# A decoder layer on one core: each engine's turn written out flat, and the experts' look-ups by pairs

## The chip, the cores and the metric

One core of a Trainium2 chip runs the whole program. The metric is device time in microseconds; lower is better. The engines work off their own queues in order and meet at semaphores: TensorE (PE, and PEld for its weight loads), VectorE (DVE), ScalarE (ACT), GpSimd (POOL) and SyncE (SP), which issues most DMAs.

## What is computed

A decoder layer on 8 batches of 256 tokens, 256 wide, in fp32. Three sublayers follow one another, each added to its input and normalised:

```python
x = _layernorm(x + mamba(x))               # a state-space scan: 512 channels, 16 states, 256 steps
x = _layernorm(x + attention_block(x, c))  # attention over the context, a 1024-wide FFN, two inner norms
x = _layernorm(x + experts(x))             # 8 of 160 experts per token, and one shared expert
# mamba, per step:  h = h * exp(d_t * A) + d_t * u_t * b_t ;  y = sum_n h_n * c_t,n
# experts:          routed = sum_e combine[t, e] * (silu(x @ w_gate[e]) @ w_down[e])
```

## The kernel before

The **front** does everything up to the routing. It runs turns, one for each batch. In turn `s` the scan of batch `s` is worked off in 16 tiles of 128 channels by 4 states by 256 steps. For each tile ScalarE makes the `decay` (exponentials, into PSUM), GpSimd the `inflow` (a product, three buffers ahead of the scan at most), VectorE does the `scan` (L1568) and the `outflow` (L1575, the product with c), and TensorE's `sum_` (L1048) adds the four states up in PSUM; after four tiles VectorE's `y` (L1581, L1584) takes the sum. Between the tiles lie the steps of other batches: the projections and the softplus of batch `s + 1` (`in_proj`, `conv_`, `x_proj`, `dt_proj`; `softplus`, `delta`, `delta_u` on VectorE, L1550 to L1561), the output projection and attention of `s - 1` (`out_proj`, `ln0`, `x1T`, `q_`, `scores`, `softmax`, `pT`, `merge`, `ln1`), the FFN and norms of `s - 2` (`x2aT`, `ffn1`, `ffn2`, `ln2`, `ln3`, `x2T`, `router`, `shared`) and the routing of `s - 3` (on VectorE `router` L1641, `shared`, `choose`, `lanes` L1690, `shared_out`, `weigh`, `address`; `rank` on TensorE, L1195 to L1199). GpSimd scatters each token's row to its eight experts' lists in DRAM (L502), eight of a batch's sixteen scatters in one turn and eight in the next.

The order is written by hand. Each engine has a function `turn(s, p)` with a loop over the 16 tiles `t`, in which a step stands at a tile number and at a place in the loop's body. Where an engine's queue waits for a semaphore, all that stands behind it waits too. A normalisation goes through three engines: moments on VectorE, `ln_root` on GpSimd, `normalise` on ScalarE. `scan` tells GpSimd of its start (`scan_go`), and `inflow` waits for that.

A **tail** finishes the last batches. Then come the **experts**: 27 turns of 8 blocks of 128 rows. For each block SP loads the rows (`tokens`) and the expert's weights (`weights`); TensorE transposes the rows (`turned`, L2103), VectorE copies them out of PSUM (L2251), TensorE does the up product (L2112), ScalarE the silu, TensorE the down product (L2119), ScalarE weighs it (`weighted`, L2151), and GpSimd scatters the result to the tokens' places (L2084). VectorE's `look_up` (L2260 to L2268) finds in the rows each token's weight and place, for four blocks (QUAD) at once, ahead of their copies. The **closing sum** adds the eight results of each token and normalises.

Of the kernel before, what the change touches and what calls it, by code (L numbers as in the profile page):

```python
# [11 lines left out]
ALU = mybir.AluOpType  # L12
AX = mybir.AxisListType

P = 128
NB, T, D = 8, 256, 256
# [33 lines left out]
QUAD = 4  # L50
NEAR = 11 * P
# [28 lines left out]
def decoder_kernel(nc, a, out):  # L80
    ctx = ExitStack()
    with ctx:
# [226 lines left out]
        EARLY = {3: 3, 4: 4, 6: 6, 7: 7, 8: 8, 9: 9, 10: 10, 11: 11, 12: 12, 13: 13, 14: 14}  # L309
# [106 lines left out]
        def front_gpsimd(pool):  # L416
# [93 lines left out]
            SOON = {9: 2, 11: 2, 12: 3, 15: 1}  # L510
            LATER = {1: 1, 2: 1, 3: 2, 5: 4}
            NSOON = sum(SOON.values())

            def turn(s, p):
                for t in range(NTAU):
                    b, bp, tl = tile_at(s, p, t + LEAD_I)
                    a_ = EARLY.get(t) if s == L7 else t
                    if a_ == 13 and exists(s - 1):
                        ln_root(s - 1, 1)
                    if t == 12 and exists(s - 2):  # L520
                        ln2_affine(s - 2, p)
                    if exists(b):
                        inflow(b, bp, tl)
                    if exists(s - 4) and s <= NB:
                        for i in range(LATER.get(t, 0)):
                            scatter(s - 4, p, NSOON + sum(LATER.get(n, 0) for n in range(t)) + i)
                    if exists(s - 3) and s < NB:
                        for i in range(SOON.get(t, 0)):
                            scatter(s - 3, 1 - p, sum(SOON.get(n, 0) for n in range(t)) + i)
                    if exists(s - 1):  # L530
                        if a_ == 4:
                            ln_root(s - 1, 0)
                        elif a_ == 6:
                            base_twice(s - 1)
                        elif a_ == 7:
                            base_x1(s - 1, 1 - p)
                        elif a_ == 8:
                            x1_offset(s - 1, 1 - p)
                        elif a_ == 14:
                            ln1_affine(s - 1)  # L540
                    if exists(s - 2):
                        if t == 0:
                            base2_(s - 2)
                        elif t == 11:
                            ln_root(s - 2, 2)
                        elif t == 12:
                            ln_root(s - 2, 3)
                    if t == 15 and s == 2:
                        pool.wait_ge(blank.sem, blank.at(4, 0))
                    if exists(s - 4) and t == 8:  # L550
                        settle(s - 4)
# [49 lines left out]
        def front_scalar(act):  # L601
# [188 lines left out]
            AHEAD = {(-1, 14): 2, (-1, 15): 3}  # L790

            def turn(s, p):
                for t in range(NTAU):
                    if t == 4 and 0 <= s < 3:
                        clear_near(s)
                    if t == 8 and s == 2:
                        clear_rest()
                    b, bp, tl = tile_at(s, p, t + LEAD_A)
                    if (s, t) in AHEAD:
                        decay(0, 0, AHEAD[s, t])  # L800
                    elif exists(b) and (b > 0 or tl > 3):
                        decay(b, bp, tl)
                    if s == 0:
                        if t == 6:
                            turned_out()
                        elif t == 8:
                            vo_out()
                    if exists(s - 3) and t == 1:
                        chosen_exp(s - 3)
                    if exists(s - 2):  # L810
                        if t == 15:
                            if s < L7:
                                shared(s - 2)
                        elif t == 2:
                            copy_out(s - 2, x2aT_f, QF, fT, x2aT_c)
                        elif 3 <= t < 6:
                            ffn1(s - 2, t - 3)
                    if exists(s + 1) and s >= 0:
                        if t == 0:
                            conv_out(s + 1, 1 - p, 1)  # L820
                        elif t in (1, 2):
                            z_in(s + 1, 1 - p, t - 1)
                        elif t == 4:
                            gates(s + 1, 1 - p)
                    a_ = EARLY.get(t) if s == L7 else t
                    if exists(s - 1):
                        if a_ == 4:
                            normalise(s - 1, 0, x1[1 - p])
                        elif a_ == 6:
                            copy_out(s - 1, x1T_f, QA, aT, x1T_c)  # L830
                    if exists(s + 1) and s >= 0:
                        if t == 6:
                            x_proj(s + 1, 1 - p)
                        elif t in (7, 8):
# [1608 lines left out]
```

## Time and profile before

| | us |
|---|---|
| median of three runs (1199.25 to 1204.76) | 1199.99 |
| the profiled execution | 1205.28 |
| its span in the trace | 1203.5 |
| the first scan starts | 43.4 |
| the front's last outflow ends | 732 |
| the experts, from the last scatters of the tail to their own last | 838 to 1138 |

Times in the rows are microseconds from the span's start. In a timeline a row has the start, the duration, the engine, the line, the operation, what it writes and reads, and in brackets how long the engine had been idle and what ended it. In a list of waits a row has who waited for whom, the total, how often, and the longest.

### The profile page before, as it was taken

To read this page: it belongs to the slowest core of one execution; us is meant where nothing else is said; L and a number is where in the kernel's file an instruction comes from.
4 is the path that set the end of the run, shared out by engine and by line. 5 is a ranking of instruction groups with operands and counts; after the bars stand their busy time and mean duration, and the time that the engine had idled before them with its cause. 6 is when DMAs were issued, how large, how long until landed. Compare 5 with 4: busy or idle time off the path is not lost. (4 is left out here: it accounts for less than half of the span.)

```text
span 1203.5 us, 17423 instructions
## 1 busy us (share of the span) xinstructions
PE 970.5 (81%) x4918; PEld 812.5 (68%) x4918; DVE 829.9 (69%) x1429; ACT 644.6 (54%) x1565; POOL 752.1 (62%) x648
## 2 busy tenths in 40 slices
PE   6688788998978988987985879931888988889576
PEld 5467666877867866876874768831777877778454
DVE  0669888788987987987989997672344444444166
ACT  4667674774764764774774444320555555556300
POOL 0444556556677877877779776563677767777500
PEclk9698999998998998997996999975999999999799
DMA  7373834634105205205105111236889888988497
GB/s 232 147 248 97 262 94 141 218 120 149 37 26 166 70 20 173 70 20 172 62 20 180 61 43 44 86 109 191 255 269 294 264 256 273 297 271 259 144 379 278
DMA packets 118461, 195.48 MB, mean 162 GB/s; under 512 B 17685, under 2 KB 83379, under 8 KB 115923
## 3 DMA queue, kind: packets, MB, share of 16 engines
q1 hardware_dynamic: 79890, 134.54, 35.7%
q0 software_dynamic: 16512, 35.19, 8.0%
q10 hardware_dynamic: 21952, 24.51, 6.4%
q8 instruction: 44, 0.72, 0.2%
q14 instruction: 63, 0.51, 0.2%
HBM read 155.21 MB, written 75.64 MB: 192 GB/s over the span
## 5 line engine op out<-in xcount | busy, mean ns | idle before, releaser
L449 POOL TENSOR_TENSOR inf_all<-bc_all,du 128x1024 f32<-128x1024 f32 x128 | 305.8, 2393 | 207.1 <-DVEq L1566 126.5
L1568 DVE TENSOR_TENSOR_SCAN DA<-DA,inf_all 128x1024 f32<-128x1024 f32 x128 | 296.8, 2319 | 24.0 <-ACT DA L676 20.8
L2084 POOL DMA_INDIRECT yp_dram<-u,sz x216 | 212.7, 985 | 97.1 <-issue 47.2
L1048 PE MATMUL Y<-hb_all,ident 128*128 128x256 f32 x1024 | 248.0, 394 | 13.7 <-DVE u L1584 10.7
L1048 PEld LDWEIGHTS Y<-hb_all,ident 128*128 128x128 f32 x1024 | 200.3, 198 | 50.0 <-DVE u L1584 15.1
L676 ACT ACTIVATE DA<-dl,a_neg 128x255 f32<-128x255 f32 x512 | 212.0, 462 | 0.2
L2112 PE MATMUL DA<-sz,hb_all 128*128 128x128 f32 x864 | 140.4, 287 | 41.6 <-DVE sz L2251 38.7
L1575 DVE TENSOR_TENSOR hb_all<-DA,bc_all 128x1024 f32<-128x1024 f32 x128 | 156.3, 1221 | 9.3 <-DVE DA L1568 0.5
L2112 PEld LDWEIGHTS DA<-sz,hb_all 128*128 128x128 f32 x864 | 117.6, 197 | 51.2 <-DVE sz L2251 47.9
L2119 PE MATMUL DA<-hb_all,sz 128*128 128x256 f32 x432 | 132.9, 391 | 0.0
L2151 ACT ACTIVATE u<-DA,sz 128x256 f32<-128x256 f32 x216 | 102.6, 475 | 48.1 <-PE DA L2119 47.7
L2144 ACT ACTIVATE sz<-DA 128x128 f32<-128x128 f32 x216 | 60.0, 278 | 107.0 <-PE DA L2112 83.7
L502 POOL DMA_INDIRECT xe_dram<-x2e,ad_i x80 | 86.1, 1077 | 19.1 <-issue 17.7
L2251 DVE COPY sz<-PB 128x256 f32<-128x256 f32 x108 | 45.7, 424 | 56.4 <-PE PB L2103 55.2
L1012 PE MATMUL PB<-xt,w_in 128*128 128x256 f32 x224 | 64.6, 439 | 22.3 <-DMA xt<-in_xT 9.5
L2251 DVE COPY sz<-QA 128x256 f32<-128x256 f32 x108 | 45.5, 421 | 49.8 <-PE QA L2103 48.9
L1012 PEld LDWEIGHTS PB<-xt,w_in 128*128 128x128 f32 x224 | 46.8, 219 | 36.4 <-DMA xt<-in_xT 9.9
L2103 PE MATMUL PB<-ident,inf_all 128*128 128x128 f32 x216 | 42.8, 281 | 34.4 <-DMA inf_all<-xe_dram 34.4
L2119 PEld LDWEIGHTS DA<-hb_all,sz 128*128 128x128 f32 x432 | 67.9, 198 | 0.3 <-ACT sz L2144 0.3
L2103 PEld LDWEIGHTS PB<-ident,inf_all 128*128 128x128 f32 x216 | 31.2, 145 | 45.9 <-DMA inf_all<-xe_dram 34.8
L673 ACT ACTIVATE DA<-zeros 128x4 f32<-128x4 f32 x128 | 22.0, 172 | 68.2 <-DVE hb_all L1575 64.5
L2260 DVE TENSOR_TENSOR sz<-inf_all,bc_all 128x32 f32<-128x32 f32 x54 | 10.4, 193 | 63.9 <-DMA inf_all<-xe_dram 51.8
(453 smaller groups left out, 1622.5 us busy)
## 6 DMA issues: line engine op xcount, KB each, us to landing
hb_all<-in_w_moe SPq DMA_DIRECT2D x216, 256.0 KB
bc_all<-bc_dram SPq DMA_DIRECT2D x32, 1024.0 KB, 5.9
inf_all<-xe_dram SPq DMA_DIRECT2D x216, 140.0 KB
bc_all<-yp_dram SPq DMA_DIRECT2D x16, 1024.0 KB, 6.1
xe_dram<-zeros ACTq DMA_DIRECT2D x2, 7420.0 KB, 24.8
xe_dram<-zeros ACTq DMA_DIRECT2D x1, 7560.0 KB, 26.1
yp_dram<-u,sz POOLq DMA_INDIRECT x216
xt<-in_xT SPq DMA_DIRECT2D x8, 256.0 KB, 3.6
```

The source lines that it names most:

```text
L449: g.tensor_tensor(inf[(b * NTAU + t) % NI][:, :, :], bc[gr][:, 0, :, :], du[p][:, c, :].unsqueeze(1).to_broadcast([P, SG, T]), ALU.mult).t ...
L502: g.indirect_dma_start(xe_dram, bass.IndirectOffsetOnAxis(ap=ad_i[b % 2][:, q, k:k + 1], axis=0), x2e[p][:, q, :].bitcast(I32), None).then ...
L676: ins = s.activation(da[:, n, 1:T], dl[p][:, c, 1:T], ACT.Exp, scale=a_neg[:, c, st:st + 1])
L1012: ins = mm(pair(PB)[:, i, :], w_in[:, k, c * P:(c + 1) * P], xt[:, k, :], start=k == 0, stop=k == KD - 1)
L1048: ins = mm(Y[:, 0:T], ident[:, :], hb[t % NH][:, n, :], start=gr == 0 and n == 0, stop=gr == NG - 1 and n == SG - 1, skip_group_check=True)
L1568: v.tensor_tensor_scan(da[:, :], da[:, :], inf[(b * NTAU + t) % NI][:, :, :].rearrange("p n t -> p (n t)"), 0.0, ALU.mult, ALU.add).then_i ...
L1575: v.tensor_tensor(hb[t % NH][:, :, :], states(DA[t % NDA]), bc[t % NG][:, 1, :, :], ALU.mult).then_inc(outflow_d.sem, 1)
L2084: g.indirect_dma_start(yp_dram, bass.IndirectOffsetOnAxis(ap=pid[:, half * UNROLL + s_:half * UNROLL + s_ + 1], axis=0), ys[s_][:, :], Non ...
L2112: ins = mm(UP[s_ % 2][:, 0:P], wt[s_][:, k * INTER:(k + 1) * INTER], xgT[s_ % 2][:, k, :], start=k == 0, stop=k == KD - 1)
L2119: mm(DN[s_ % 2][:, 0:D], h1[s_ % 2][:, :], wt[s_][:, KD * INTER:], start=True, stop=True).then_inc(dn_f.sem, 1)
L2151: s.activation(ys[s_][:, :], DN[s_ % 2][:, 0:D], ACT.Identity, scale=both[:, s_, 0:1]).then_inc(dn_c.sem, 1)
L2251: v.tensor_copy(xgT[s_ % 2][:, :, :], XT[s_ % 2][:, 0:KD * P].rearrange("p (k t) -> p k t", k=KD)).then_inc(xgT_c.sem, 1)
```

## The change

In the front, the loops over tiles are taken away: each engine's `turn` is one list of steps in order, with the scan's tiles written out among them. The steps are the same; their places change. VectorE reads the router and the shared expert ahead of scan 0 instead of behind it, `y` of the last four tiles of the batch before behind scan 1, `lanes` behind scan 3, `ln0` behind scan 4, `softmax` behind scan 9, `delta` and then `ln2` ahead of scan 12. TensorE does `conv_` and `shared` of the turn's end ahead of the last sum and the router, and `shared` gets a wait for the copy of x2T, which the router's used to cover. GpSimd's scatters and roots and ScalarE's copies move too. In the experts a look-up takes two blocks (PAIR) and stands behind their copies; the rows' buffers are released by the look-up instead of the copy.

```diff
@@ VectorE's turn
-                for t in range(NTAU):
-                    if exists(s):
-                        scan(s, t)
...
+                if exists(s - 3):
+                    router(s - 3)
+                    shared(s - 3)
+                if exists(s):
+                    scan(s, 0)
+                if exists(s - 3):
+                    shared_out(s - 3, 1 - p)
+                if exists(s):
+                    outflow(s, 0)
+                if exists(s - 3):
+                    choose(s - 3, key)
+                if exists(s):
+                    scan(s, 1)
+                if exists(s - 1):
+                    y(s - 1, 1 - p, 3)
...
+                    scan(s, 3)
+                if exists(s - 3):
+                    lanes(s - 3)
+                if exists(s):
+                    outflow(s, 3)
+                    scan(s, 4)
+                if exists(s - 1):
+                    ln0(s - 1, 1 - p)
...
+                    scan(s, 9)
+                if exists(s - 1):
+                    softmax(s - 1)
...
+                    outflow(s, 11)
+                if exists(s + 1):
+                    softplus(s + 1, 1 - p)
+                    softplus_max(s + 1, 1 - p)
+                    delta(s + 1, 1 - p)
+                if exists(s - 2):
+                    ln2(s - 2, p)
+                if exists(s):
+                    scan(s, 12)
+                    v_(s)
+                    outflow(s, 12)
+                if exists(s + 1):
+                    delta_u(s + 1, 1 - p)
+                if exists(s - 2):
+                    ln3(s - 2, p)
+                if exists(s - 1):
+                    ln1(s - 1)
@@ TensorE's turn, its start and its end
+                if exists(s - 1):
+                    sum_(s - 1, 14)
+                if exists(s - 3):
+                    shared_out(s - 3)
+                if exists(s + 1) and s >= 0:
+                    conv_(s + 1, 1)
+                if exists(s - 1):
+                    sum_(s - 1, 15)
+                if exists(s + 1) and s >= 0:
+                    in_proj(s + 1, 2)
+                if exists(s - 3):
+                    rank(s - 3)
+                if exists(s):
+                    sum_(s, 0)
...
+                    sum_(s, 12)
+                if exists(s - 2):
+                    x2T(s - 2, p)
+                if exists(s + 2) and s > -2:
+                    conv_(s + 2, 0)
+                if exists(s - 2) and s < L7:
+                    shared(s - 2)
+                if exists(s):
+                    sum_(s, 13)
+                if exists(s - 2):
+                    router(s - 2)
             def shared(b):
+                pe.wait_ge(x2T_c.sem, x2T_c.at(b, 1))
                 if exists(b + 1):
@@ ScalarE's turn, parts
+                if exists(s + 1) and s >= 0:
+                    z_in(s + 1, 1 - p, 0)
+                if exists(s):
+                    decay(s, p, 4)
...
+                    dt_proj(s + 1, 1 - p, 1)
+                    softplus(s + 1, 1 - p)
+                if exists(s - 1):
+                    softmax(s - 1)
+                if exists(s):
+                    decay(s, p, 11)
@@ GpSimd's turn, parts
+                    inflow(s, p, 9)
+                if exists(s - 4):
+                    settle(s - 4)
+                if exists(s - 3):
+                    scatter(s - 3, 1 - p, 0)
+                    scatter(s - 3, 1 - p, 1)
+                if exists(s - 1):
+                    base_twice(s - 1)
+                if exists(s - 3):
+                    scatter(s - 3, 1 - p, 2)
+                if exists(s):
+                    inflow(s, p, 10)
...
+                if exists(s - 2):
+                    ln_root(s - 2, 3)
+                if exists(s - 1):
+                    ln_root(s - 1, 1)
+                if exists(s):
+                    inflow(s, p, 14)
@@ the experts
             def tokens(i, s_, r):
-                if xgT_c.at(i - 1, s_ + 1, True):
-                    sp.wait_ge(xgT_c.sem, xgT_c.at(i - 1, s_ + 1))
+                if gt_d.at(i - 1, s_ // PAIR + 1, True):
+                    sp.wait_ge(gt_d.sem, gt_d.at(i - 1, s_ // PAIR + 1))
...
             def look_up(i, h, half):
-                lo, hi = h * QUAD, (h + 1) * QUAD
-                at = bass.ds(i * UNROLL + lo, QUAD)
+                lo, hi = h * PAIR, (h + 1) * PAIR
+                at = bass.ds(i * UNROLL + lo, PAIR)
...
             def body(i):
                 for s_ in range(UNROLL):
-                    if s_ % QUAD == 0:
-                        look_up(i, s_ // QUAD, i % 2)
                     turned(i, s_)
+                    if s_ % PAIR == PAIR - 1:
+                        look_up(i, s_ // PAIR, i % 2)
```

## Rows read from the trace of the kernel before

**Rows 1.** Busy time by stretch: a steady turn, the last batch's tail, the experts.
```profile
core 0: us, PE busy (x) PEld busy (x) DVE busy (x) ACT busy (x) POOL busy (x), PEclk, DMA share, GB/s
465.40:556.80 91.40, 80.33 (x363) 67.18 (x363) 80.27 (x98) 56.60 (x133) 69.51 (x56) 0.93 0.25 87
732.00:838.00 106.00, 60.45 (x355) 51.88 (x354) 58.99 (x250) 30.10 (x71) 59.34 (x60) 0.82 0.35 118
838.00:1138.00 300.00, 256.50 (x1724) 223.61 (x1723) 124.89 (x426) 163.81 (x433) 212.71 (x216) 0.96 0.83 256
```
**Rows 2.** Page, costliest groups: the scan and the outflow, mean ns behind the comma.
```profile
L1568 DVE TENSOR_TENSOR_SCAN DA<-DA,inf_all 128x1024 f32<-128x1024 f32 x128 | 296.8, 2319 | 24.0 <-ACT DA L676 20.8
L1575 DVE TENSOR_TENSOR hb_all<-DA,bc_all 128x1024 f32<-128x1024 f32 x128 | 156.3, 1221 | 9.3 <-DVE DA L1568 0.5
```
**Rows 3.** VectorE's waits in the steady turn from 465.4 to 556.8 us.
```profile
DVE cum L1690 <- PE QF L1199: 4.4, 1, 4.4
DVE Y L1581 <- PE Y L1048: 2.1, 2, 1.9
DVE nmx L1610 <- PE QA L1085: 1.5, 1, 1.5
DVE x2e L1629 <- PE QF L1161: 0.8, 1, 0.8
```
**Rows 4.** GpSimd's timeline: the experts' scatters, the first and the last.
```profile
842.39 1.00 POOL L2084 DMA_INDIRECT yp_dram<-u,sz  x1 [14.94 <-ACT u L2151]
...
1136.30 0.99 POOL L2084 DMA_INDIRECT yp_dram<-u,sz  x1 [0.30 <-issue]
```
**Rows 5.** Page, costliest groups: the experts' scatters, idle time before them last.
```profile
L2084 POOL DMA_INDIRECT yp_dram<-u,sz x216 | 212.7, 985 | 97.1 <-issue 47.2
```
**Rows 6.** Waits of VectorE and TensorE in the experts, 838 to 1138 us.
```profile
DVE sz L2260 <- DMA inf_all<-xe_dram: 41.5, 33, 3.2
...
PE DA L2112 <- DVE sz L2251: 38.7, 36, 2.7
```
**Rows 7.** VectorE's waits over the whole execution, those of the front.
```profile
DVE DA L1568 <- ACT DA L676: 20.8, 10, 12.5
DVE cum L1690 <- PE QF L1199: 17.2, 4, 4.4
...
DVE Y L1581 <- PE Y L1048: 11.2, 11, 2.7
DVE nmx L1610 <- PE QA L1085: 11.1, 6, 3.8
...
DVE x L1604 <- PE QA L1060: 7.1, 3, 3.2
...
DVE x2e L1629 <- PE QF L1161: 4.0, 5, 0.8
```
**Rows 8.** ScalarE's timeline in the first turn: the two copies of z.
```profile
65.16 0.60 ACT L625 ACTIVATE sz<-PB 128x512 f32<-128x512 f32 x1 [2.08 <-PE PB L1012]
67.84 0.60 ACT L625 ACTIVATE sz<-PB 128x512 f32<-128x512 f32 x1 [2.08 <-PE PB L1012]
```
**Rows 9.** TensorE's timeline in that steady turn: before x2T, x2T, behind it.
```profile
536.29 1.97 PE L1012 MATMUL PB<-xt,w_in 128*128 128x256 f32 x8 [0.34 <-DVE vv L1590]
548.02 1.11 PE L1066 MATMUL QF<-ident,x2e 128*128 128x128 f32 x4 [9.77 <-ACT x2e L720]
548.93 3.62 PE L1012 MATMUL PB<-xt,w_in 128*128 128x256 f32 x8
```
**Rows 10.** Timeline: `delta_u` in a steady turn; cast, scan, GpSimd's step in turn 7.
```profile
538.43 3.25 DVE L1561 TENSOR_TENSOR du<-dl,u 128x1024 f32<-128x1024 f32 x1
...
681.36 3.81 DVE L1706 CAST ad_i<-ad_f 128x16 int32<-128x16 f32 x1
681.45 5.84 DVE L1568 TENSOR_TENSOR_SCAN DA<-DA,inf_all 128x1024 f32<-128x1024 f32 x1
...
684.10 1.04 POOL L469 TENSOR_TENSOR x2a<-x2a 128x512 f32<-128x512 f32 x1
```

More of the change, by code:

```diff
@@ L50 @@
 QUAD = 4
+PAIR = 2
 NEAR = 11 * P
@@ L509, in front_gpsimd @@
             pool.sem_inc(settled.sem, 1)
-            SOON = {9: 2, 11: 2, 12: 3, 15: 1}
-            LATER = {1: 1, 2: 1, 3: 2, 5: 4}
-            NSOON = sum(SOON.values())
+            NSOON = 8
             def turn(s, p):
-                for t in range(NTAU):
[L516 to L551, printed above, removed]
@@ new lines, in turn @@
+                if exists(s - 2):
+                    normalise(s - 2, 2, x2[p])
+                if exists(s + 2) and s > -2:
+                    x_in(s + 2, 0)
+                if s == -1:
+                    decay(0, 0, 2)
+                if exists(s):
+                    decay(s, p, 14)
+                if exists(s - 2):
+                    normalise(s - 2, 3, x2[p])
+                if exists(s + 2) and s > -2:
+                    x_in(s + 2, 1)
+                if s == -1:
+                    decay(0, 0, 3)
@@ new lines, in turn @@
+                if exists(s - 1):
+                    normalise(s - 1, 1, x2a)
+                if exists(s):
+                    decay(s, p, 15)
+                if exists(s - 2):
+                    copy_out(s - 2, x2T_f, QF, fT, x2T_c)
+                if exists(s + 1) and s >= 0:
+                    decay(s + 1, 1 - p, 0)
+                if exists(s + 2) and s > -2:
+                    conv_out(s + 2, p, 0)
+                if exists(s - 2) and s < L7:
+                    shared(s - 2)
@@ new lines, in turn @@
+                if exists(s - 1):
+                    out_proj(s - 1, 1 - p)
+                if exists(s + 1) and s >= 0:
+                    in_proj(s + 1, 3)
+                if exists(s):
+                    sum_(s, 1)
+                if exists(s - 2):
+                    x2aT(s - 2)
+                if exists(s):
+                    sum_(s, 2)
+                if exists(s - 2):
+                    ffn1(s - 2, 0)
+                if exists(s):
+                    sum_(s, 3)
+                if exists(s + 1) and s >= 0:
+                    x_proj(s + 1, 1 - p)
@@ new lines, in turn @@
+                if exists(s - 3):
+                    weigh(s - 3, x2e[1 - p], key)
+                    address(s - 3)
+                if exists(s):
+                    scan(s, 6)
+                    outflow(s, 6)
+                    scan(s, 7)
+                    outflow(s, 7)
+                    scan(s, 8)
+                    outflow(s, 8)
+                    scan(s, 9)
+                if exists(s - 1):
+                    softmax(s - 1)
+                if exists(s):
+                    outflow(s, 9)
+                    scan(s, 10)
+                    y(s, p, 1)
+                    outflow(s, 10)
+                    scan(s, 11)
+                    outflow(s, 11)
@@ L1796, in ln0_last @@
+                if exists(s - 1):
+                    ln1(s - 1)
+                if exists(s):
+                    y(s, p, 2)
+                    scan(s, 13)
+                    outflow(s, 13)
+                    scan(s, 14)
+                    outflow(s, 14)
+                    scan(s, 15)
+                    outflow(s, 15)
             def ln0_last():
```

381 lines of the change are left out of this document (189 added, 192 removed).

## The prediction, made blind

> **What bounds the kernel now.** I read the stretches first, then VectorE's waits, then the queue of the engine that is busiest in each stretch. The front (eight batches, one turn each) takes the first 732 us, the last batch's tail 106, the experts 300, the closing sum the rest. In a steady turn of 91.4 us VectorE is busy 80.3, TensorE 80.3, GpSimd 69.5 and ScalarE 56.6 [rows 1]. VectorE works off a chain that no other engine can shorten: 16 tiles, each a scan of 2.32 and an outflow of 1.22 us [rows 2], and the small steps between them. Its idle time in that turn is 11.1 us, and 8.8 of that are four named waits [rows 3]: the reader should see that all four are for TensorE, which was late because of where its own queue put the work, not because it is full. Without them the turn is 91.4 - 8.8 = 82.6 us on VectorE. TensorE's own floor is its busy 80.3, so it is only some 2 us behind as the next to be late, and GpSimd is 13 us behind.
>
> In the experts the order is another. GpSimd issues 216 indirect scatters, each 0.99 us with 0.30 before it [rows 4]: 216 x 1.29 = 278 us out of the 294.9 from the first (842.4) to the end of the last (1137.3). Its idle time there is 97.1 us [rows 5]; less the first wait (14.9) and 215 x 0.30 = 64.5, what is left to win is 17.7 us. VectorE waits 41.5 us for four blocks' rows at its look-ups, with the copies queued behind them, and TensorE waits 38.7 us for those copies [rows 6], so most of that is not on the path: GpSimd's queue covers it.
>
> **The front, part by part.** The change writes out each engine's queue for a turn. No instruction is added or taken out of the front; the one new wait is `shared` for x2T_c on TensorE. So the sum goes by VectorE's waits over the whole front [rows 7], each against how far its step moves.
> - `lanes` (17.2 us in 4 waits, longest 4.4): goes from behind scan 1 to behind scan 3, two tiles or 7.1 us later [rows 2], while `rank` keeps its place behind `in_proj` 2 on TensorE. TensorE's x2aT, queued for `lanes`, gets it at about the time it did before, since the 4.4 us wait is gone. All 17.2 go.
> - `y` of the batch before (11.2 in 11 waits): goes from ahead of scan 1 to behind it, 2.3 us later, against 1.9 in a steady turn [rows 3]. 8 go; the waits of the other `y`s and the one in the tail stay.
> - `softmax` (11.1): behind scan 9 instead of ahead of it, 2.3 us later, against 1.5 in a steady turn and 3.8 once. 9 go.
> - `ln0` (7.1): behind scan 4 instead of ahead of it. 6 go.
> - `ln2` (4.0): to behind `delta`, some 7 us later. 4 go.
> - Scans that wait for ScalarE's decay (20.8): 12.5 of it is one wait in the first turn, where decay 4 stood behind the second copy of z. That copy ended 2.7 us after the first [rows 8], and decay 4 now stands between them: 2.7 go. Of the other 8.3 I take 5, since the decays now stand ahead of copies and exponentials that wait for TensorE.
> Sum: 17.2 + 8 + 9 + 6 + 4 + 7.7 = 52 us.
>
> What is late next: I laid one steady turn end to end for the queues, with the durations that the turn from 465.4 on shows. VectorE's turn closes at 81 to 83 us. Four places have under 0.7 us to spare: inflow 10 (on GpSimd behind seven scatters, two inflows and `base_twice`), decay 11 (on ScalarE behind softplus and softmax), inflow 14 (behind `ln_root` 1, which waits for `ln1`), and the router of the batch, which VectorE now reads ahead of scan 0 and which TensorE issues last, behind conv, `shared` and sum 13. The new wait of `shared` for x2T_c holds back just these two, sum 13 and the router, and through them the next turn's first scan. TensorE waits 9.8 us for x2T now, and the eight matmuls after it take 3.62 us instead of 1.97 at the lower of its two clocks (1.2 against 2.4 GHz) [rows 9]; in the new order conv and `shared` come after it too, so if x2T were as late again they and the router would be late by some 4 us a turn. In my walk x2T's chain (`ln3`, `ln_root`, `normalise`) ends before TensorE gets there, as `ln3` no longer waits behind `delta_u`'s stall and only two scatters precede `ln_root`. ScalarE's `chosen_exp` moves some 10 us later, still ahead of `weigh` in tile 5, which waits for it. For these margins I charge 1 us a turn, 8 us (bounds: nothing, or 27 us if half of the sum comes back). Front: -52 + 8 = -44 us.
>
> VectorE's steps from SBUF to SBUF are the unknown: `delta_u` took 3.25 us beside GpSimd's inflow, and in turn 7 a cast of 16 columns took 3.81 and the scan behind it 5.84 instead of 2.29, until GpSimd was through with two steps of its own [rows 10]. The new order moves them against each other. It gains at most 2.0 us in each turn and 3.6 in the last, or loses as much per caught step; I take nothing, the mean of ends that lie on both sides. The Trainium skill, SBUF — State Buffer, section "SBUF: two separate sides", says that VectorE and GpSimd share one pair of ports as an exclusive lock: who starts first holds it for the whole instruction, and the other stands still. The rows agree: scan and cast went on when GpSimd's second step, begun at 684.10, was through [rows 10]. By that rule the time would depend on who comes first at five steps a turn, and it is the rival below that ends slower.
>
> **The experts.** The look-up of four blocks stood ahead of their copies; now each pair has one behind its copies. That is 54 more look-ups of four instructions, some 0.85 us each, 46 us of VectorE, which is busy 125 of the 300 us there [rows 1]: hidden in idle time, and behind a copy rather than ahead of it. If that cover failed, each would hold a copy up by 0.85 us. On SP a block's rows now wait for the pair's look-up instead of the copy, about 2 us later, and the weights of the same block are queued behind that; those wait for a later event (the down product) anyway. The fourth block's rows used to be wanted three blocks early, 3 x 1.29 = 3.9 us; the longest wait for rows was 3.2 us [rows 6], so it should be gone. Then GpSimd's issue alone sets the stage. Of the 17.7 us I take 11.5 (the rest stays for the first turns' and DMAs' own lateness), and the first scatter comes 1.5 us earlier, as the first copies wait no longer for four blocks: -13 us. Bounds: 0 and -19.
>
> **Sum.** -44 - 13 = -57. The profiled execution took 1205.28 us (span 1203.5 and 1.8 around it): 1148.3. It stands 5.3 us above the median of the three timed runs (1199.99), so the forecast is 1143 us.
>
> **Rivals.**
> - *The waits move on to TensorE.* It is 2 us behind VectorE per turn [rows 1], in order, and every tile's sum must pass through it. If half of the front's sum comes back, and the experts give 10: 1205.3 - 26 - 10 - 5.3 = 1164 us. For it: the four narrow margins. Against: its 9.8 us wait is slack, and the slow matmuls behind it are part of its 80.3.
> - *The look-ups don't do what they are for.* GpSimd's issue is the bound and its 17.7 us are the DMAs' (busy 0.83 of that stage [rows 1]): 1156 us with the front as forecast.
> - *Everything goes.* All 69 us of waits [rows 7] and all 19 of the experts: 1112 us.
> - *No change.* The router's read waits 9 us at the head of each of five turns, with scan 0 queued behind it (45 us, all that the front wins), and the experts give 3: 1197 us. It takes the x2T wait of now, whole [rows 9].
> - *Slower: the shared steps.* Place: the mask, the cast of the addresses, `delta`, `delta_u` and `ln3`'s add, once a turn. Price: 3.55 us each when caught as in turn 7 [rows 10]. Less the 2.0 already paid at `delta_u` and some 0.5 at the mask, four caught cost 14.2 - 2.5 = 11.7 us in each of six turns, 70 us, against 57 won: 1213 us. It decides from three caught per turn (57 / 6 = 9.5 us). Against it: in the steady turns of before only `delta_u` was caught for long, and the cast now meets scatters, not inflows.
>
> **How the numbers follow.** Chances: forecast 0.55, look-ups without gain 0.10, TensorE 0.15, everything 0.08, no change 0.05, slower 0.07. The first three hold 0.80; with the bounds of their terms they reach from 1116 (1200 - 65 - 19: nothing lost at the margins, a part of the remaining waits won, too) to 1174 (1200 - 26: half of the front's sum, nothing in the experts). A measurement of this kernel can tell 0.5%, 6 us. Faster by more than that: 0.55 + 0.10 + 0.15 + 0.08 = 0.88; within: 0.05; slower: 0.07.
>
> **What would show it.** Right: steady turns of 82 to 85 us; no VectorE wait for L1199's rank, and none over 0.5 us at y, softmax, ln0 and ln2; TensorE's wait for x2T under 3 us and a granted clock nearer 1; the scatters of the experts at 1.29 us apart almost throughout, with TensorE ahead of them. Wrong: a wait at the router's read at the head of each turn; scans that wait for inflow 10 or 14; `delta_u`, the mask or the cast over 3 us in every turn; scatters that still wait for ScalarE; or a stage that is late for DMA with its share over 0.95.

## The result, and the profile after

The change takes 1119.1 us against 1205.0 for the kernel before, each the median of ten timed runs: a ratio of 0.931, with a 95% interval of 0.927 to 0.934. The forecast was 1143 (range 1116 to 1174), 24 us more than the change takes. The profiled execution took 1118.9 us, with a span of 1117.1, 86.4 less than before's 1203.5.

Where the 86.4 us went is read from the two traces by stretch. The busy time by stretch of the change (the columns are those of [rows 1]) has first the front from its first scan to its last outflow, then one steady turn, then the tail, then the experts from their first scatter to the end of the last:

```profile
42.58:665.82 623.24, 580.65 (x2612) 481.63 (x2613) 589.58 (x651) 422.24 (x998) 466.50 (x350) 0.97 0.36 118
426.39:507.47 81.08, 77.98 (x367) 65.50 (x365) 79.05 (x98) 56.42 (x134) 68.58 (x56) 1.00 0.28 98
665.82:772.80 106.98, 62.05 (x369) 53.41 (x368) 60.96 (x257) 31.36 (x76) 60.94 (x63) 0.82 0.36 121
772.80:1051.12 278.32, 249.92 (x1702) 217.32 (x1700) 153.32 (x636) 143.94 (x429) 212.81 (x216) 0.99 0.87 275
```

The same view of the kernel before, for its whole front and its tail:

```profile
43.41:732.18 688.77, 590.49 (x2603) 489.05 (x2604) 600.20 (x651) 422.18 (x997) 474.73 (x352) 0.93 0.34 107
732.18:842.39 110.21, 64.66 (x378) 55.78 (x377) 60.32 (x256) 31.66 (x76) 59.16 (x60) 0.81 0.34 116
```

| | before, us | after, us | won |
|---|---|---|---|
| up to the first scan | 43.4 | 42.6 | 0.8 |
| front | 688.8 | 623.2 | 65.5 |
| of it VectorE idle | 88.6 | 33.7 | 54.9 |
| of it VectorE busy | 600.2 | 589.6 | 10.6 |
| tail | 110.2 | 107.0 | 3.2 |
| experts, first scatter to last | 294.9 | 278.3 | 16.6 |
| closing sum | 66.2 | 66.0 | 0.2 |

This steady turn, from 426.4 us on, takes 81.1 us instead of 91.4 [rows 1], and VectorE is busy for 79.05 of them; in that turn no wait of VectorE reaches 0.2 us. Its waits over the whole execution (who waited for whom, total, how often, longest):

```profile
DVE DA L1654 <- ACT DA L712: 13.1, 9, 8.0
...
DVE Y L1667 <- PE Y L1106: 3.3, 4, 1.7
...
DVE key L1727 <- PE QF L1231: 0.7, 1, 0.7
```

Against [rows 7], `lanes` (17.2), softmax (11.1), `ln0` (7.1) and `ln2` (4.0) have no wait left in the front, `y` went from 11.2 to 3.3 (1.8 of that was in the tail) and the decays from 20.8 to 13.1. TensorE's 9.77 us standstill at x2T [rows 9] is gone, and the matmuls behind it run at the higher of its two clocks: sixteen in 3.62 us, where eight of the same size took that before. The granted clock of the turn is 1.00, against 0.93. TensorE's timeline there (start, duration, in brackets the idle time before):

```profile
493.28 1.89 PE L1070 MATMUL PB<-xt,w_in 128*128 128x256 f32 x8
496.27 1.99 PE L1106 MATMUL Y<-hb_all,ident 128*128 128x256 f32 x8 [1.09 <-DVE u L1670]
498.10 0.60 PE L1124 MATMUL QF<-ident,x2e 128*128 128x128 f32 x4
498.53 3.62 PE L1079 MATMUL PB<-xin,w_tap 128*128 128x256 f32 x16
```

VectorE's own steps changed too. In the timeline of VectorE and GpSimd, the same turn, the mask (L1751), the cast of the addresses (L1792) and `delta_u` (L1647):

```profile
431.47 2.36 POOL L449 TENSOR_TENSOR inf_all<-bc_all,du 128x1024 f32<-128x1024 f32 x1
431.49 2.54 DVE L1751 TENSOR_SCALAR msk_b<-rep 128x320 bf16<-128x320 f32 x1
...
458.36 0.17 DVE L1792 CAST ad_i<-ad_f 128x16 int32<-128x16 f32 x1
...
489.95 1.49 DVE L1647 TENSOR_TENSOR du<-dl,u 128x1024 f32<-128x1024 f32 x1
...
490.54 1.87 POOL L502 DMA_INDIRECT xe_dram<-x2e,ad_i  x1 [0.17 <-issue]
```

`delta_u` takes 1.49 instead of 3.25 [rows 10]; the mask, on the other hand, is **caught**, which is to say that it stands still until a step of GpSimd's is through: it starts 0.02 us behind an inflow and ends 0.20 us after it, where 0.33 us is the shortest that it takes in any front here.

In the experts GpSimd's issue sets the time: 278.3 us for 216 scatters are 1.29 each. The page's group of the scatters, which answers to [rows 5], and ScalarE's waits in that stretch:

```profile
L2201 POOL DMA_INDIRECT yp_dram<-u,sz x216 | 212.8, 985 | 79.1 <-issue 40.2
```
```profile
ACT u L2268 <- DMA yp_dram<-u,sz: 88.3, 114, 2.2
```

ScalarE now waits for finished scatters, where the scatters used to wait for ScalarE.

### The profile page after: what moved, and what is told of

It reads as the page before. It is cut to its first block and busy times, and to the rows that moved or that the text cites. A ratio compares the mean times of both kernels' runs of the same rounds, so it can differ in the third digit from the quotient of the medians.

```text
span 1117.1 us, 17645 instructions
## 1 busy us (share of the span) xinstructions
PE 956.4 (86%) x4918; PEld 801.2 (72%) x4918; DVE 849.8 (76%) x1645; ACT 625.9 (56%) x1565; POOL 745.7 (67%) x648
## 5 line engine op out<-in xcount | busy, mean ns | idle before, releaser
L449 POOL TENSOR_TENSOR inf_all<-bc_all,du 128x1024 f32<-128x1024 f32 x128 | 300.5, 2364 | 102.3 <-DVEq L1652 53.5
L1654 DVE TENSOR_TENSOR_SCAN DA<-DA,inf_all 128x1024 f32<-128x1024 f32 x128 | 293.1, 2290 | 16.1 <-ACT DA L712 13.1
L1106 PEld LDWEIGHTS Y<-hb_all,ident 128*128 128x128 f32 x1024 | 197.5, 195 | 55.5 <-DVE u L1670 26.3
L2236 PE MATMUL DA<-hb_all,sz 128*128 128x256 f32 x432 | 136.6, 398 | 19.1 <-ACT sz L2261 18.2
L2229 PE MATMUL DA<-sz,hb_all 128*128 128x128 f32 x864 | 132.9, 277 | 3.1 <-issue 2.9
L2229 PEld LDWEIGHTS DA<-sz,hb_all 128*128 128x128 f32 x864 | 114.3, 193 | 3.9 <-issue 3.3
L2236 PEld LDWEIGHTS DA<-hb_all,sz 128*128 128x128 f32 x432 | 65.4, 191 | 29.5 <-ACT sz L2261 28.2
L1070 PE MATMUL PB<-xt,w_in 128*128 128x256 f32 x224 | 57.5, 402 | 15.4 <-DMA xt<-in_xT 9.8
L1070 PEld LDWEIGHTS PB<-xt,w_in 128*128 128x128 f32 x224 | 43.8, 200 | 25.8 <-DMA xt<-in_xT 10.2
L1079 PE MATMUL PB<-xin,w_tap 128*128 128x256 f32 x224 | 51.1, 380 | 2.7 <-ACT du L654 2.0
```

Source lines behind the costliest of these rows:

```text
L449: g.tensor_tensor(inf[(b * NTAU + t) % NI][:, :, :], bc[gr][:, 0, :, :], du[p][:, c, :].unsqueeze(1).to_broadcast([P, SG, T]), ALU.mult).t ...
L1070: ins = mm(pair(PB)[:, i, :], w_in[:, k, c * P:(c + 1) * P], xt[:, k, :], start=k == 0, stop=k == KD - 1)
L1106: ins = mm(Y[:, 0:T], ident[:, :], hb[t % NH][:, n, :], start=gr == 0 and n == 0, stop=gr == NG - 1 and n == SG - 1, skip_group_check=True)
L1654: v.tensor_tensor_scan(da[:, :], da[:, :], inf[(b * NTAU + t) % NI][:, :, :].rearrange("p n t -> p (n t)"), 0.0, ALU.mult, ALU.add).then_i ...
L2229: ins = mm(UP[s_ % 2][:, 0:P], wt[s_][:, k * INTER:(k + 1) * INTER], xgT[s_ % 2][:, k, :], start=k == 0, stop=k == KD - 1)
L2236: mm(DN[s_ % 2][:, 0:D], h1[s_ % 2][:, :], wt[s_][:, KD * INTER:], start=True, stop=True).then_inc(dn_f.sem, 1)
```

## The experiments

Two theories of the front were set against each other. **A**, the prediction's: each wait of VectorE was won because the step that reads stands later. **B**: TensorE was late because it stood still at x2T; the order of TensorE's and ScalarE's queues freed it, and VectorE's moves are not needed. "VectorE idle" and "busy" below are for the front, worked out from the busy time by stretch between its first scan and last outflow, as in the table above. Each ratio is to the kernel before as timed in the same round (median 1201.7 to 1202.6 us; 1205.0 for the change).

| kernel | us | ratio to before (95%) | front | VectorE idle, busy | experts |
|---|---|---|---|---|---|
| the change | 1119.1 | 0.931 (0.927 to 0.934) | 623.2 | 33.7, 589.6 | 278.3 |
| front_only | 1138.4 | 0.947 (0.944 to 0.949) | 622.3 | 33.8, 588.6 | 293.6 |
| vector_pool_new | 1210.6 | 1.008 (1.005 to 1.011) | 712.3 | 127.5, 584.8 | 278.5 |
| tensor_scalar_new | 1177.5 | 0.980 (0.977 to 0.983) | 679.1 | 79.2, 599.9 | 278.3 |
| vector_old | 1166.9 | 0.970 (0.965 to 0.974) | 668.9 | 77.2, 591.7 | 278.4 |
| gpsimd_old | 1129.0 | 0.938 (0.933 to 0.942) | 632.8 | 34.5, 598.2 | 278.3 |
| four_back | 1130.6 | 0.942 (0.937 to 0.946) | 634.2 | 39.2, 595.0 | 278.3 |
| router_behind | 1126.5 | 0.937 (0.932 to 0.942) | 628.9 | 41.6, 587.4 | 278.3 |
| x2T_ahead | 1123.9 | 0.936 (0.931 to 0.941) | 625.3 | 40.4, 584.9 | 278.6 |
| mask_free | 1112.7 | 0.926 (0.921 to 0.931) | 612.5 | 32.0, 580.5 | 278.4 |
| mask_free_first | 1114.2 | 0.926 (0.923 to 0.929) | 615.2 | 34.5, 580.7 | 278.6 |
| quad_behind | 1119.5 | 0.930 (0.925 to 0.935) | 624.4 | 34.1, 590.3 | 278.6 |
| pair_ahead | 1121.6 | 0.933 (0.928 to 0.938) | 623.2 | 35.1, 588.1 | 279.3 |

### Front and experts apart

`front_only` has the change's turns and the experts of before:

```diff
             def body(i):
                 for s_ in range(UNROLL):
+                    if s_ % QUAD == 0:
+                        look_up(i, s_ // QUAD, i % 2)
                     turned(i, s_)
-                    if s_ % PAIR == PAIR - 1:
-                        look_up(i, s_ // PAIR, i % 2)
```

> The front's new orders with the experts of before (look-ups of four blocks ahead of their copies). If front and experts are worth what the two traces show for each (front 66 us; from the last outflow to the experts' last scatter 20 us), the time is the change's 1119 plus 20 = 1139 us, the first scatters wait for ScalarE again and the idle time of GpSimd above 0.30 us per scatter is again near 17 us. Rival: the stretch behind the front shortened for another reason than the look-ups (a better state at its start): then no more than 5 us come back, 1119 to 1124.

It took 1138.4 us, 19.3 more than the change. The front keeps its 622.3, and the experts are back at 293.6 from first to last scatter, 15.2 more. In the two traces a further 1.6 us lie in the tail and 4.0 in the closing sum (70.0 against 66.0); that sum is the same in all kernels here and takes 65.7 to 70.0 us in them, so these 4.0 are not shown to be the look-ups'. VectorE's waits for four blocks' rows are those of [rows 6] again:

```profile
DVE sz L2376 <- DMA inf_all<-xe_dram: 40.2, 33, 3.2
```

### What of the look-ups' edit wins

`quad_behind` keeps the place and goes back to four blocks:

```diff
-PAIR = 2
+PAIR = 4
```

> The change, but the experts' look-ups take four blocks, behind the four copies. If the place (behind the copies) wins the 20 us of the experts, 1119 to 1122 us. If the number of blocks per look-up does, most of the 20 us come back, 1132 to 1139 us: the weighing of a quad's first block waits for the fourth block's copy, three blocks or 3 x 1.29 = 3.9 us later, once in every quad that has no lead left.

`pair_ahead` keeps two blocks and goes back to the place, and to the copy as what frees the rows:

```diff
             def body(i):
                 for s_ in range(UNROLL):
+                    if s_ % PAIR == 0:
+                        look_up(i, s_ // PAIR, i % 2)
                     turned(i, s_)
-                    if s_ % PAIR == PAIR - 1:
-                        look_up(i, s_ // PAIR, i % 2)
```

> The change, but the experts' look-ups of two blocks stand ahead of the copies of both, and the rows' buffers are released by the copies again. If the place wins the 20 us, most of them come back, 1132 to 1139 us, with VectorE waiting for rows ahead of its copies. If the number of blocks does, 1119 to 1124 us, as rows are then wanted one block early and no longer three.

Both theories fell in the form that exactly one half wins: each half alone wins all but 1 us of it, 278.6 and 279.3 us. In `pair_ahead` VectorE waits for rows only 2.1 us in all:

```profile
DVE sz L2377 <- DMA inf_all<-xe_dram: 2.1, 5, 0.7
```

So what cost 16 us before was the product of both, four blocks' rows wanted ahead of the first one's copy. Rows wanted one block early come in time; and behind the copies four blocks are as good as two: ScalarE waits for `quad_behind`'s look-ups, but the scatters still come 1.29 us apart.

```profile
ACT u L2268 <- DVE sz L2383: 72.8, 51, 2.1
```

### The engines' orders, put back one or two at a time

In `vector_pool_new` TensorE's and ScalarE's turns are those of before, in `tensor_scalar_new` VectorE's and GpSimd's, in `vector_old` VectorE's alone, in `gpsimd_old` GpSimd's alone. Each is the whole function, here by the first lines of VectorE's:

```diff
             def turn(s, p):
-                if exists(s - 3):
-                    router(s - 3)
-                    shared(s - 3)
...
+                for t in range(NTAU):
+                    if exists(s):
+                        scan(s, t)
+                    if exists(s - 3):
+                        if t == 0:
+                            router(s - 3)
...
```

> The change whole, but TensorE's and ScalarE's turns are those of before; VectorE's and GpSimd's are the new ones. Theory A (VectorE's moves win its waits): lanes, y, softmax, ln0 and ln2 keep their 44 us, only the decay waits and the narrow places come back, about 1119 + 15 = 1134 us. Theory B (TensorE's standstill at x2T is the cause): the standstill of some 9 us stays in the steady turns and TensorE stays late at the head of the next turn, where VectorE now reads the router first; 1119 + 30 to 55 = 1149 to 1174 us, with waits at the router's read.

> The change whole, but VectorE's and GpSimd's turns are those of before; TensorE's and ScalarE's are the new ones. Theory A: VectorE's waits come back with its old places, 40 to 45 us, 1159 to 1164 us. Theory B: TensorE is early, the waits for it stay away; what comes back is delta_u caught beside GpSimd's inflow (1.7 us a turn) and the later ln3, 1125 to 1140 us.

`vector_pool_new` takes 0.5 to 1.1% more than before, although the experts' 16 us are won in it: its front takes 712 us, 24 more than before's. Theory A is wrong by 77 us, and B's upper end by 37. VectorE's waits in one of its turns (472.4 to 571.0 us), then TensorE's:

```profile
DVE acc L1690 <- PE QA L1225: 10.8, 1, 10.8
DVE DA L1605 <- ACT DA L713: 4.8, 3, 2.6
DVE x L1641 <- PE QA L1097: 3.4, 1, 3.4
```
```profile
PE QF L1103 <- ACT x2e L757: 4.3, 1, 4.3
PE QF L1232 <- DVE msk_b L1702: 3.3, 1, 3.3
PE PB L1049 <- ACT sz L662: 3.1, 1, 3.1
```

VectorE's new order reads `shared_out` ahead of outflow 0, and TensorE's old one makes it behind `conv_` and `in_proj` 2: 10.8 us of waiting at the head of each steady turn. Over the whole execution that makes 44.1 us, and scans that wait for ScalarE's decays another 45.7, against 20.8 before [rows 7]:

```profile
DVE DA L1605 <- ACT DA L713: 45.7, 24, 9.8
DVE acc L1690 <- PE QA L1225: 44.1, 4, 11.1
```

`ln0` waits 18.6 us in all, against 7.1 before, though it stands later. TensorE's and ScalarE's orders were put back together; what each is worth alone was not tried.

`tensor_scalar_new` wins only 9.7 us of the front (688.8 to 679.1): here A, with 1159 to 1164, is nearer than B, but 13 us short. Nor do the waits come back where they stood. `lanes` and `ln0`, 24.3 us of [rows 7], have no wait at VectorE's old places; `y` and `ln2` wait in their stead, about three times as long as before. VectorE's waits over the whole execution:

```profile
DVE Y L1632 <- PE Y L1071: 35.4, 13, 5.1
DVE x2e L1680 <- PE QF L1184: 11.1, 6, 2.1
```

> The change, but VectorE's turn is that of before; TensorE's, ScalarE's and GpSimd's are the new ones. If VectorE's order is what TensorE's needs (router and shared expert read ahead of scan 0, delta ahead of scan 12), most of what was lost with VectorE's and GpSimd's old turns together (1177) stays lost: 1150 to 1177 us, with y of the batch before waiting some 5 us a turn. If GpSimd's order was what was missing there, 1119 to 1135 us.

> The change, but GpSimd's turn is that of before. If GpSimd's order is worth nothing by itself (the prediction had no gain for it), 1119 to 1122 us. If it takes part, by the steps of VectorE that stand still beside inflows (delta_u took 3.25 us in the turns of before, 1.5 in the change) and by ln_root 3 behind three scatters, 2 to 5 us come back in each of five steady turns: 1129 to 1144 us, with delta_u over 3 us.

`vector_old` took 1166.9: VectorE's order is what TensorE's needs, and is worth 48 us beside the other three. GpSimd's is worth 10.6 us with VectorE's old one (1177.5 to 1166.9), 8.2 of that in VectorE's busy time. In a steady turn VectorE and TensorE wait for each other, VectorE (452.6 to 543.6 us) in the first fence, TensorE in the second:

```profile
DVE Y L1668 <- PE Y L1107: 4.4, 1, 4.4
DVE key L1728 <- PE QF L1232: 2.2, 1, 2.2
DVE x2e L1716 <- PE QF L1220: 2.0, 1, 2.0
```
```profile
PE Y L1107 <- DVE u L1671: 3.3, 1, 3.3
PE PB L1071 <- DVE vv L1677: 2.1, 1, 2.1
PE QA L1119 <- DVE acc L1740: 1.7, 1, 1.7
```

Over its whole front VectorE waits 29.6 us at `y` (3.3 in the change), 11.3 at `ln2`, 4.7 at the router and 4.0 at softmax (0.7 and nothing there); `lanes` and `ln0` again have no wait.

`gpsimd_old` is of another kind. VectorE is hardly more idle than in the change (34.5 against 33.7), but 8.6 us busier: the add of `ln3` is caught beside an inflow in all six turns, at 2.84 us instead of 0.68. That is 12.9 us; the mask and a cast, caught less, give 4.2 back. The timeline of one:

```profile
495.42 1.48 DVE L1612 TENSOR_TENSOR du<-dl,u 128x1024 f32<-128x1024 f32 x1
...
495.78 3.34 POOL L450 TENSOR_TENSOR inf_all<-bc_all,du 128x1024 f32<-128x1024 f32 x1
...
496.83 2.84 DVE L1686 TENSOR_TENSOR x2e<-x2e,x 128x512 f32<-128x512 f32 x1
```

Here they go in the order of their starts: `delta_u` first, the inflow behind it (3.34 us instead of 2.36), and the add until 0.55 us after the inflow. The expectation named `delta_u` as the step that would be caught; it was the next one, and `delta_u` stayed at 1.5.

### Single steps put back

`four_back` puts back the four moves that carried most of the prediction's sum:

```diff
+                if exists(s - 1):
+                    y(s - 1, 1 - p, 3)
                 if exists(s):
                     scan(s, 1)
-                if exists(s - 1):
-                    y(s - 1, 1 - p, 3)
+                if exists(s - 3):
+                    lanes(s - 3)
                 if exists(s):
                     outflow(s, 1)
...
+                if exists(s - 1):
+                    softmax(s - 1)
+                if exists(s):
                     scan(s, 9)
-                if exists(s - 1):
-                    softmax(s - 1)
```

> The change whole, but four of VectorE's steps stand again where they stood: lanes behind scan 1, y of the batch before ahead of scan 1, ln0 ahead of scan 4, softmax ahead of scan 9. Theory A (the prediction's): each wait was won by moving the reading step back, so they return: 17.2 + 8 + 9 + 6 = 40 us, 1159 us. Theory B: TensorE was late because it stood 9.8 us at x2T; with that gone it is early enough for the old places too. In the trace of the change rank ends at 435.3 and lanes would be reached at 436.2, sum 15 ends at 432.9 against 434.0, out_proj at 442.6 against 445.4, the scores at 469.3 against 469.1: at most some 0.3 us a turn, 1119 to 1123 us.

It took 1130.6, between B's 1119 to 1123 and A's 1159, and the front 11.0 us more than the change's. Only 5.5 of these are idle time; A had 40 coming back. `lanes` and `ln0` have no wait at all at their old places. The other 5.5 are VectorE's busy time, and 5.4 us are what the cast of the addresses took longer in two turns, caught by an inflow that now comes beside it (the scan's record behind it begins early and holds the same stall):

```profile
466.80 2.85 DVE L1792 CAST ad_i<-ad_f 128x16 int32<-128x16 f32 x1
466.89 4.88 DVE L1654 TENSOR_TENSOR_SCAN DA<-DA,inf_all 128x1024 f32<-128x1024 f32 x1
...
467.26 2.36 POOL L449 TENSOR_TENSOR inf_all<-bc_all,du 128x1024 f32<-128x1024 f32 x1
```

`router_behind` puts VectorE's reads of the router and the shared expert behind scan 0 again:

```diff
-                if exists(s - 3):
-                    router(s - 3)
-                    shared(s - 3)
                 if exists(s):
                     scan(s, 0)
+                if exists(s - 3):
+                    router(s - 3)
...
                 if exists(s):
                     outflow(s, 0)
                 if exists(s - 3):
+                    shared(s - 3)
                     choose(s - 3, key)
+                    shared_out(s - 3, 1 - p)
```

> The change, but VectorE reads the router and the shared expert behind scan 0 (and outflow 0) again, with the rest of both engines' new order kept. Theory of the pair: TensorE's new order has shared_out, which waits for VectorE's step, ahead of conv_ and sum 15, so the two orders belong together: a read 3.5 us later holds back TensorE's queue, y of the batch before waits again, and some 2 to 3 us come back in each of five turns: 1119 + 10 to 15 = 1129 to 1134 us. Rival: the place of this read is free, as TensorE has 1.8 us to spare there before it waits for y: 1119 to 1122 us.

At 1126.5 it lies between the two (263 to 660 us): TensorE waits 15.9 us in five turns for VectorE's `shared` (first fence), and VectorE 8.1 us at `y` of the batch before, whose sum is queued behind that (second); in the change the waits at `y` there are 1.0 us:

```profile
PE QA L1247 <- DVE hs L1732: 15.9, 5, 3.3
```
```profile
DVE Y L1667 <- PE Y L1106: 8.1, 3, 4.8
```

`x2T_ahead` gives TensorE's standstill back, in part:

```diff
+                if exists(s - 2):
+                    x2T(s - 2, p)
                 if exists(s + 2) and s > -2:
                     in_proj(s + 2, 1)
                 if exists(s):
                     sum_(s, 12)
-                if exists(s - 2):
-                    x2T(s - 2, p)
```

> The change, but TensorE has x2T ahead of in_proj 1 and sum 12, as before. In the trace of the change sum 11 ends at 493.4 and the copy that x2T waits for (normalise 3) at 496.5, so TensorE would stand still for 3 us there and reach conv, shared, sum 13 and the router some 2.3 us later; the router has 0.7 us to spare before VectorE reads it. Theory B (where TensorE's queue puts x2T is worth time): 1.6 to 3 us more in each of five to six turns, 1119 + 8 to 18 = 1127 to 1137 us, with waits of VectorE at the router's read at the heads of turns. Rival: TensorE makes it up before anyone needs it: 1119 to 1122 us.

TensorE stands still at x2T for 2.9 us in the turn from 430.7 on, as expected, and for 19.7 in the six turns, a third of the 58.4 of before. VectorE waits at the router's read, but that is 6.2 us in five turns:

```profile
DVE key L1727 <- PE QF L1231: 6.2, 5, 2.6
```

VectorE's busy time fell by 4.7 us at the same time, as the mask was caught less (5.3 us less in all), so that the front is only 2.1 us longer. The price of x2T's place is the 6.8 us of idle time that came back (40.4 against 33.7), 5.5 of them at the router's read and all a little under the theory's 8; that the mask hid most of it is chance. At 1123.9 us the time lies between theory and rival.

### The caught mask

`mask_free` swaps two steps of GpSimd's, so that a scatter and not an inflow stands beside the mask:

```diff
+                if exists(s - 4):
+                    scatter(s - 4, p, 9)
                 if exists(s):
                     inflow(s, p, 2)
-                if exists(s - 4):
-                    scatter(s - 4, p, 9)
-                if exists(s):
                     inflow(s, p, 3)
```

> The change, with one swap in GpSimd's turn: scatter 9 ahead of inflow 2 instead of behind it. In the change VectorE's mask (TENSOR_SCALAR msk_b) takes 2.5 to 2.8 us in turns 4 to 6 and 1.9 in turn 7, and each time it ends 0.2 us after inflow 2; where VectorE's turn of before meets the new TensorE's it takes 0.33 us. Theory of the shared step: the mask stands still while GpSimd's inflow runs, so with a scatter beside it instead it takes 0.33 to 1 us, VectorE's turns 4 to 7 are 1.5 to 2.2 us shorter each, 1119 - 7 = 1112 us (1110 to 1114). Rival (TensorE, busy 78 of 81 us a turn, is the bound already): the mask is shorter, but the time comes back as a wait for TensorE later in the turn; 1117 to 1120 us.

The mask takes 0.33 us in the last four turns that have it. The timeline of the turn from 423.8 on:

```profile
428.94 0.33 DVE L1750 TENSOR_SCALAR msk_b<-rep 128x320 bf16<-128x320 f32 x1
...
429.17 0.96 POOL L502 DMA_INDIRECT xe_dram<-x2e,ad_i  x1 [0.30 <-issue]
...
430.15 2.36 POOL L449 TENSOR_TENSOR inf_all<-bc_all,du 128x1024 f32<-128x1024 f32 x1
```

The steady turns take 78.9 to 79.3 us, the front 612.5 instead of 623.2, and the whole 1112.7. The two ratios' intervals overlap (0.921 to 0.931 and 0.927 to 0.934), so it is the turns of the trace that show the gain; `mask_free_first`, which has the same swap, repeats them (78.9 to 79.3). TensorE, busy 78 of 81 us in the change, was not the bound yet.

`mask_free_first` adds an attempt on the longest wait left in the front, 8.0 us for decay 4 in the first turn:

```diff
+                if s == 0:
+                    decay(s, p, 4)
+                    decay(s, p, 5)
                 if exists(s + 1) and s >= 0:
                     conv_out(s + 1, 1 - p, 1)
...
+                if s == 0:
+                    sum_(s, 0)
+                    sum_(s, 1)
                 if exists(s + 1) and s >= 0:
                     conv_(s + 1, 1)
```

> The swap of scatter 9 and inflow 2 (1112.7 us), and in the first turn alone the decays 4 and 5 ahead of ScalarE's convolution copies and sums 0 and 1 ahead of TensorE's conv_. Scan 4 of that turn waits 8.04 us for decay 4, and outflow 4 needs sum 0, which stands behind the convolution. Theory: most of the wait goes, and 2 to 4 us of it come back as the next batch's chain (convolution to softplus) is later by what was put ahead of it: 4 to 6 us, 1107 to 1109 us. Rival: the whole chain of the next batch sets the end of that turn, so the wait moves to its softplus: 1111 to 1114 us.

1114.2: nothing won. The wait moved, though not to the softplus, as the rival had it, but to the first `y` of that turn, whose sum stands behind the next batch's convolution; this is VectorE's timeline:

```profile
71.61 0.49 DVE L1672 SCALAR_TENSOR_TENSOR Y<-u,d_par,Y 128x256 f32<-128x256 f32 x1 [7.56 <-PE Y L1108]
```

## Why the prediction was right, and where it was not

The time lies in the range, between the forecast (1143) and the rival "everything goes" (1112), and nearer to the rival. Of the profiled execution's 1205.28 us the forecast took off 57; the change took off 86.4. Point by point:

- **The bound.** Right. VectorE's chain sets a steady turn: busy 79.05 of 81.1 us, TensorE 77.98 behind it. The walk gave 81 to 83 us for a turn; three steady turns of the change take 81.1 to 82.7, and with VectorE's mask shorter in `mask_free` they take 78.9 to 79.3.
- **The sum of the waits, 52 us.** Right in size: VectorE's idle time fell by 54.9. By terms, forecast against measured from [rows 7]: `lanes` 17.2 and 17.2, `y` 8 and 6.1 in the front (the other 1.8 went in the tail, where it was to stay), softmax 9 and 11.1, `ln0` 6 and 7.1, `ln2` 4 and 4.0, decays 7.7 and 7.7 (the long one gave 4.5 of it, not 2.7).
- **The reason for that sum failed, and that the sum fits is in good part luck.** The step was "against how far its step moves". With the four steps put back, 5.5 us of idle time return, not 40; with all of VectorE's old places, `lanes` and `ln0` still have no wait; and with VectorE's new order on TensorE's and ScalarE's old one the idle time is 39 us above before's. Theory B failed as well. What the runs show is that the gain belongs to the pair: idle time is 88.6 with the old orders, 77 with VectorE's alone put back, 127 with TensorE's and ScalarE's put back, 33.7 with all new. The traces show the hand-overs by which each waits for the other: `shared`, `shared_out`, `y`, the router. Of `vector_old`'s 43.5 us of idle time above the change's, `four_back` (5.5) and `router_behind` (7.9) make 13.4. By their waits the 43.5 are 26 more at `y`, 11 more at `ln2`, 4 more each at the router and at softmax, and 3 less at the decays. So `ln2`'s old place is the likely home of 11; but neither that move nor the earlier `delta` was tried by itself, and the rest stays open.
- **The charge for narrow margins, 8 us.** Too much. Of the four places named, two are seen, once each: the router's read with 0.7 us, and scan 14 behind inflow 14 with 0.3, in the last turn. x2T's chain ended before TensorE came there, as the walk had it, and the wait went whole.
- **The shared steps, taken at nothing.** This term was mis-sized. VectorE's busy time fell by 10.6 us (each step counted as far as its record reaches beyond the one before): `delta_u` 7.4 and the cast 3.9, as [rows 10] priced them, and the add of `ln3` 2.1, less 5.5 for the mask and 1.5 for another cast, which take longer now; the other 4.2 are pieces of at most 1.5 us. With GpSimd's old order 8.6 of the 10.6 are lost again (`gpsimd_old`). "The mean of ends that lie on both sides" was no reading of a row: which steps meet an inflow in the new order could have been walked through, as the queues were.
- **The rival that ends slower** goes by a mechanism that the runs confirm, with a lower price: a caught step lost at most 2.9 us in the kernels with VectorE's or GpSimd's new order (2.2 the mask at 431.49, 2.7 the cast of `four_back`); only in `tensor_scalar_new` the cast lost 3.6, twice. In the change about one a turn was caught. That three caught per turn would decide is a wrong sum: less the 2.5 already paid they make 8.2 us, under the 9.5 that a turn would have to lose, so it takes four. The Trainium skill, SBUF — State Buffer, section "SBUF: two separate sides", has the pair of ports locked for a whole instruction by who starts first. This case's traces agree in part: the mask that started 0.02 us behind an inflow took 2.54 us, and 0.33 where the inflow came later. But the start in the record does not settle it. One turn earlier the mask starts 0.18 us ahead of the inflow, while a scatter still runs, and it is the mask that stands still; so does the cast of `four_back`, 0.46 us ahead. In `vector_pool_new` GpSimd was idle when the mask started, 0.24 us ahead of the inflow, and it took 0.33. The change at that mask:

```profile
349.04 0.96 POOL L502 DMA_INDIRECT xe_dram<-x2e,ad_i  x1 [0.30 <-issue]
349.85 2.73 DVE L1751 TENSOR_SCALAR msk_b<-rep 128x320 bf16<-128x320 f32 x1
350.03 2.35 POOL L449 TENSOR_TENSOR inf_all<-bc_all,du 128x1024 f32<-128x1024 f32 x1
```

- **The experts, 13 us.** The mechanism was right, the size too low: 16.6 of the 17.7 us went instead of 11.5, and nothing stayed for the DMAs, whose share rose to 0.87. The look-ups cost VectorE 30 us of busy time there, not 46 (153.3 against 123.4). The 1.5 us for an earlier first scatter are not shown: it came 107.0 us after the last outflow against 108.6 in `front_only`, but other kernels with the look-ups of the change have 106.8 to 108.8 and `quad_behind` 110.1. The sum did not part the two halves of the edit; either would have done.
- **Not forecast:** the 3.2 us of the tail, where VectorE's wait of 1.8 us at `y` is gone, and 0.8 ahead of the first scan.

## What to carry to other kernels

Where engines wait for one another several times in a turn, their orders are one thing: half of a new order can be slower than the old one, and the size of a wait tells what there is to win, not which move wins it. When the waits are gone, compare each step with the shortest time that it takes anywhere in the trace; a mask of 2.5 us that takes 0.33 elsewhere pointed to a swap on another engine, worth 10.7 us of the front. And where an edit joins two means, try each alone: here either sufficed.

## What had not been expected of the hardware

The stall between VectorE and GpSimd goes both ways: an inflow beside `delta_u` took 3.34 us instead of 2.36, and a scatter's issue 1.87 instead of 0.96, while `delta_u` itself took 1.49 instead of the 1.22 of the first turns, beside a step of GpSimd's that had started 0.86 us ahead of it; in `vector_old`, where only a scatter ran beside it, it took 1.22 and the scatter 1.96. And a shorter standstill left TensorE's clock where it was: with 2.9 us at x2T in one turn of `x2T_ahead` the granted clock of that turn is 1.00, where before's turn with 9.77 us had 0.93 [rows 1]:

```profile
430.69:510.63 79.94, 77.06 (x367) 65.73 (x366) 76.94 (x99) 56.34 (x133) 66.24 (x54) 1.00 0.27 93
```
